# Second attention: the gate as a tanh, mask addition and row maximum in one VectorE instruction

**Profile.** One profiled execution on the slowest core, in us unless ns is written; L12 is line 12 of the kernel. 1 busy time (PEld: TensorE's weight loads), 2 busy tenths in 40 slices (PEclk: granted clock), 3 DMA queues, 4 the chain that ended last, 5 costly groups with the idle time before them and its releaser, 6 DMA issues.

```text
span 1586.2 us, 20700 instructions
## 1 busy us (share of the span) xinstructions
PE 1253.6 (79%) x7707; PEld 812.6 (51%) x7707; DVE 1114.3 (70%) x2379; ACT 786.2 (50%) x1291; POOL 244.4 (15%) x237
## 2 busy tenths in 40 slices
PE   2478888888445439999999767998998988987792
PEld 1235545544224424444444334767767867775671
DVE  5887777772787884666666688786786786715668
ACT  1155666556223226999999722343343343333550
POOL 3701111110002020000000112120111102102360
PEclk9999999999556757999999977999999999998995
DMA  7000000000000003343434100000000000000010
GB/s 201 1 1 1 1 1 1 1 1 1 0 0 1 11 4 127 130 151 131 152 132 144 40 1 1 1 1 1 1 1 1 1 1 1 1 1 27 28 54 26
DMA packets 29278, 54.87 MB, mean 35 GB/s; under 512 B 3598, under 2 KB 21307, under 8 KB 25083
## 3 DMA queue, kind: packets, MB, share of 16 engines
q1 hardware_dynamic: 29178, 53.56, 10.1%
HBM read 52.21 MB, written 1.31 MB: 34 GB/s over the span
## 4 chain that ended last, share of the span: by engine, by line
PE 59%; DVE 25%; issue 6%; ACT 5%; POOL 4%; SPq 0%; DMA 0%; POOLq 0%; DVEq 0%; ACTq 0%
PE psum L1922 10%; PE psum L1461 7%; DVE l_QA L544 5%; PE psum L1448 4%; PE psum L1450 4%; PE psum L1449 4%; PE psum L1903 3%; PE psum L1904 3%; PE psum L861 3%; PE psum L1870 2%; PE psum L1859 2%; PE psum L1860 2%; PE psum L1883 2%; PE psum L787 1%; PE psum L749 1%
## 5 line engine op out<-in xcount | busy, mean ns | idle before, releaser
L376 POOL TENSOR_TENSOR rstd<-ve,mhalf 128x2 f32<-128x2 f32 (+3 forms) x60 | 53.6, 894 | 1088.7 <-DVE ve L367 1088.6
L1807 ACT ACTIVATE l_PT<-psum 128x512 f32<-128x512 f32 x192 | 112.5, 597 | 191.5 <-PE psum L1904 189.0
L544 DVE TENSOR_REDUCE l_QA<-psum 128x1 f16<-128x512 f32 x256 | 168.0, 687 | 42.4 <-PE psum L787 41.4
L1922 PEld LDWEIGHTS psum<-l_V,l_PT 128*128 128x128 f32 x1536 | 182.2, 192 | 17.1 <-issue 10.0
L1922 PE MATMUL psum<-l_V,l_PT 128*128 128x65 f32 x1536 | 184.0, 271 | 0.0
L666 ACT ACTIVATE l_PT<-psum 128x1024 f32<-128x1024 f32 x128 | 130.8, 1029 | 64.9 <-PE psum L845 63.9
L1685 DVE TENSOR_REDUCE l_nm<-psum 128x1 f32<-128x768 f32 x128 | 118.3, 952 | 47.8 <-PE psum L1884 45.6
L1538 DVE SCALAR_TENSOR_TENSOR e_a<-e_v,e_cg 128x512 f32<-128x512 f32 x128 | 88.6, 692 | 84.6 <-ACT e_v L1504 84.6
L787 PE MATMUL psum<-l_KT,l_QT 128*128 128x512 f16 x256 | 102.2, 403 | 46.3 <-DVE l_QA L544 41.0
L1461 PE MATMUL psum<-e_a,e_wT 128*128 128x512 f32 x258 | 132.4, 596 | 0.0
L1903 PE MATMUL psum<-l_QHH,l_KHL 128*128 128x256 f16 x384 | 94.8, 276 | 18.4 <-ACT l_PT L1807 15.6
(11 more groups left out here) (388 smaller groups left out, 2460.3 us busy)
## 6 DMA issues: line engine op xcount, KB each, us to landing
e_C<-comb_rows SPq DMA_DIRECT2D x32, 1024.0 KB, 4.6
e_wn<-in_L_ffn_w SPq DMA_DIRECT2D x33, 128.0 KB, 2.0
l_m<-in_mask_Bx1xSxS_if SPq DMA_DIRECT2D x8, 512.0 KB, 3.8
e_wn<-in_L_ffn_w SPq DMA_DIRECT2D x33, 64.0 KB, 2.0
padb<-in_mask_BxS_ik SPq DMA_DIRECT2D x1, 1024.0 KB
out<-X SPq DMA_DIRECT2D x2, 512.0 KB, 3.2
X<-in_x SPq DMA_DIRECT2D x1, 896.0 KB, 11.3
Wkv<-in_L_xattn_Wkv SPq DMA_DIRECT2D x1, 512.0 KB
```

The lines of the kernel that those rows point to most:

```text
L544: dve.tensor_reduce(QA[:, u, n % QT, n // QT, NEGMAX:NEGMAX + 1], bk(4 + n % 2), AX.X, ALU.max, negate=True).then_inc(S["l0_max"], 1)
L1922: ins = pe.matmul(bk(2 + c % 2)[:, at:at + HD2 + 1], PT2[:, h % 2, t, j * P:(j + 1) * P], V2[:, u, t, h, :], start=(t == 0), stop=(t == KB ...
```

**Starting point.**

| what | value |
|---|---|
| median of 3 runs | 1582.92 us (1581.03 to 1583.16) |
| the profiled execution: its own time, its span | 1588.06 us, 1586.2 us |
| busy share of the span: PE, VectorE, ScalarE, GpSimd | 79%, 70%, 50%, 15% |
| start of the score matmuls (L1187) in passes 2 and 3 | 506.55 us, 522.33 us |
| end of the stage's last addition to X (L1140) | 551.87 us |
| 487 to 507 us: VectorE busy, PE busy, granted clock | 17.15 us, 10.94 us, 0.67 |
| 507 to 523 us: VectorE busy, PE busy, granted clock | 14.35 us, 9.98 us, 0.71 |
| 523 to 538 us: VectorE busy, PE busy, granted clock | 13.36 us, 7.21 us, 0.84 |
| 538 to 552 us: VectorE busy, PE busy, granted clock | 11.13 us, 9.04 us, 0.71 |

**Reference program.**

```python
def _L1_xattn_ref(query, key, value, mask, gate_w, gate_b):
    scores = jnp.einsum('bqd,bkd->bqk', query, key) / jnp.sqrt(d_k)
    valid = (mask != 0)[:, None, :] & causal[None, :, :]
    scores = jnp.where(valid, scores, -jnp.inf)
    row_valid = valid.any(axis=-1, keepdims=True)
    attn = jax.nn.softmax(jnp.where(row_valid, scores, 0.0), axis=-1)
    attn = attn * row_valid.astype(attn.dtype)
    attention_output = jnp.einsum('bqk,bkv->bqv', attn, value)
    gate = jax.nn.sigmoid(query @ gate_w.T + gate_b)
    return gate * attention_output

x = x + _L1_xattn_ref(_layernorm(x), ctx_1024, ctx_1024, mask_BxS2_ik1, L1_xattn_gate_w, L1_xattn_gate_b)
```

**Modification.** The masked scores are now stored negated: two instructions of VectorE, one for each half of 256 columns, compute -(scores + mask) and its minimum over the row, which is the negated maximum. The exponential reads them with the scale -S1. ScalarE takes tanh(z/2) where it took exp(-z), and VectorE makes the gate of it as 0.5 tanh(z/2) + 0.5, where it took 1/(1 + exp(-z)).

```diff
--- before.py
+++ after.py
@@ -1102,7 +1102,7 @@
                     pool.wait_ge(S["l1_bias"], 2 * i + u + 1)
                     mask(i + 1, u)
 
-        L1_OWN = 2 + 2 * (3 + 1) + 2 * 4 + 2
+        L1_OWN = 2 + 2 * (2 + 1) + 2 * 3 + 2
 
         def l1_vector(dve):
             def turn(own, i, last=False):
@@ -1112,8 +1112,10 @@
                 for u in range(2):
                     dve.wait_ge(S["l1_mask"], 2 * i + u + 1)
                     dve.wait_ge(S["l1_S"], 2 * i + u + 1)
-                    own.step(dve, dve.tensor_tensor(l1_s[:, u], bk(4 * u + 1).rearrange("p (t k) -> p t k", k=SQ), l1_mask[:, u], ALU.add))
-                    own.step(dve, dve.tensor_reduce(l1_nmax[:, u], l1_s[:, u], AX.X, ALU.max, negate=True))
+                    for j in range(QT):
+                        ins = dve.tensor_tensor_reduce(l1_s[:, u, j, :], bk(4 * u + 1)[:, j * SQ:(j + 1) * SQ], l1_mask[:, u, j, :],
+                                                       -1.0, 3e38, ALU.add, ALU.min, l1_nmax[:, u, j:j + 1])
+                    own.step(dve, ins)
                     own.step(dve, dve.tensor_scalar(l1_valid[:, u], l1_nmax[:, u], -0.5 * NEG1, None, ALU.is_lt))
 
                     dve.scalar_tensor_tensor(l1_bias[:, u], l1_nmax[:, u], S1, l1_valid[:, u], ALU.mult, ALU.mult).then_inc(S["l1_bias"], 1)
@@ -1126,8 +1128,7 @@
                     pair_normalise(dve, i + 1, 2 * B, l1_xn).then_inc(S["xn"], 2)
                 for u in range(2):
                     dve.wait_ge(S["l1_e"], 2 * i + u + 1)
-                    own.step(dve, dve.tensor_scalar(l1_e[:, u], l1_e[:, u], 1.0, None, ALU.add))
-                    own.step(dve, dve.reciprocal(l1_e[:, u], l1_e[:, u]))
+                    own.step(dve, dve.tensor_scalar(l1_e[:, u], l1_e[:, u], 0.5, 0.5, ALU.mult, ALU.add))
                     own.step(dve, dve.tensor_tensor(l1_rinv[:, u], l1_sum[:, u], l1_none[:, u], ALU.add))
                     own.step(dve, dve.reciprocal(l1_rinv[:, u], l1_rinv[:, u]))
                 for u in range(2):
@@ -1164,11 +1165,11 @@
                 for u in range(2):
                     act.wait_ge(S["l1_bias"], 2 * i + u + 1)
                     for j in range(QT):
-                        ins = act.activation(l1_p[:, u, j, :], l1_s[:, u, j, :], ACT.Exp, bias=l1_bias[:, u, j:j + 1], scale=S1,
+                        ins = act.activation(l1_p[:, u, j, :], l1_s[:, u, j, :], ACT.Exp, bias=l1_bias[:, u, j:j + 1], scale=-S1,
                                              accum_out=l1_sum[:, u, j:j + 1])
                     ins.then_inc(S["l1_p"], 1)
                     act.wait_ge(S["l1_z"], 2 * i + u + 1)
-                    act.activation(l1_e[:, u], l1_z[:, u], ACT.Exp, scale=-1.0).then_inc(S["l1_e"], 1)
+                    act.activation(l1_e[:, u], l1_z[:, u], ACT.Tanh, scale=0.5).then_inc(S["l1_e"], 1)
                 for u in range(2):
                     act.wait_ge(S["l1_pt"], 2 * i + u + 1)
                     act.activation(l1_pT[:, u], bk(4 * u)[:, 0:3 * P].rearrange("p (n q) -> p n q", q=P), ACT.Copy).then_inc(S["l1_pT"], 1)
```

**Outcome.** New time over old: 0.9915, so faster.

| what | before | after |
|---|---|---|
| median | 1582.89 us (1581.03 to 1583.16, 4 runs) | 1569.22 us (1567.90 to 1569.64, 4 runs) |
| ratio | | 0.9915, 95% interval 0.9898 to 0.9932 |
| the profiled execution: its own time, its span | 1588.06, 1586.2 us | 1567.90, 1566.1 us |
| first score matmul of the stage | 491.02 us | 487.14 us |
| last addition to X ends | 551.87 us | 529.87 us |

The kernel is faster by 10.8 to 16.1 us. The two profiled executions differ by 20.1 us, and that difference is not all the change's: 3.9 us of it lie before the stage, in code that is the same in both.

What follows compares the result with a forecast made beforehand. VectorE was taken to bound the second attention, with TensorE's score matmuls in the loop. Terms 10.6 + 1.6 + 2.4 + 0.7 = 15.3 us saved gave 1567.6 us, range 1561.5 to 1574.

Steps and rivals of the forecast that it cites:

- Reciprocal, three passes: Gate in the second attention's first three passes: dropping the 1753 ns reciprocal, twice a pass, saves 10.6 us; nothing hides it.
- Reciprocal, last pass: Gate in the last pass: the product then waits for the attend matmuls, so only 1.6 us are saved.
- Fused mask instruction: Mask addition and maximum fused: about 0.6 us per batch; second batches 2.4 us in four passes, first 0.7 in two.
- Slack and clock: Attend and transpose chain keeps about 0.25 us slack: up to 2 us lost; a shifted granted clock moves a few more.
- Table loads: ScalarE switching tanh and exponential tables: 16 loads, 20.5 us in series, ending at 1588 us; little weight, slower overall 0.03.

**Why the prediction was right in its total, and where a term was off.**

**Main cause.** The change made the kernel 10.8 to 16.1 us faster, and it is the gate that does it. Changing the gate alone (tanh on ScalarE, no wide reciprocal on VectorE) gave ratios of 0.9913 and 0.9918 in two comparisons, 13.0 to 13.8 us; the whole change gave 0.9915 and 0.9901. The wide reciprocal took 1753 ns twice a pass, on the chain from one pass's scores to the next, and doing it twice lengthened the passes before the last by 3.57 to 3.59 us each and the stage by 14.3 us. ScalarE's part earns nothing: its tanh takes the 0.40 us that the exponential took.

The stage, from its first score matmul to the end of its last addition to X, can be cut at two landmarks in each pass: the start of the second batch's masking and the end of its bias. Sums over the four passes, in us, one trace of each kernel and two of the whole change:

| stretch | before | whole change | whole change, again | gate alone | mask part alone |
|---|---|---|---|---|---|
| start of the scores to the second masking | 18.43 | 15.32 | 14.13 | 16.14 | 18.45 |
| second masking to the end of its bias | 7.23 | 4.68 | 4.65 | 7.21 | 4.70 |
| end of the bias to the next scores or the stage's end | 35.19 | 22.73 | 21.95 | 23.52 | 35.23 |
| the stage | 60.85 | 42.73 | 40.73 | 46.87 | 58.38 |

Of the 18.1 us that the stage lost, 12.5 lie behind the bias, where the wide reciprocal stood. The gate alone also shortened the first row by 2.3 us, although it changes no instruction there: the score matmuls ran faster.

**Reciprocal, three passes (forecast 10.6 us): right.** In the stretch behind the bias each of the three passes lost 3.56 or 3.57 us, 10.7 us together. The attend matmuls (softmax numerators times context), which in the second pass had ended 3.8 us before the product that needs them, still end 0.40 us before it; the reciprocal was hidden behind nothing.

**Reciprocal, last pass (forecast 1.6 us): right.** From the end of the second batch's bias to the end of the stage the trace had 7.50 us before (544.37 to 551.87) and has 5.74 after (524.13 to 529.87), 1.76 less. As foretold, the product now waits for the attend matmuls, 1.24 us. They were at much the same pace in both traces, 2.93 and 2.77 us; in the second trace of the whole change they took 1.60 us, and this stretch 4.96.

**Fused mask instruction (forecast 0.6 us a batch, 3.1 us in all): its price right, its worth over-sized for the time.** From its first start to the start of the next step the fused pair takes VectorE 0.81 us (491.90 to 492.71) where the addition and the maximum took 1.45 (511.29 to 512.74). For the second batches, forecast at 2.4 us, the second row of the table gives 2.5 us. For the first batches, forecast at 0.7 us, the fused pair alone gave nothing in the stage (18.45 us in the first row against 18.43): VectorE then waited for the second batch's scores in all four passes. In the first trace of the whole change they gave nothing in the first and third pass and 0.6 us each in the second and fourth, where the score matmuls ran faster and held VectorE back no longer. But fused alone, with the gate as before, the kernel took the same time: ratio 1.0000, at most 2.1 us faster, where the prediction counted 3.1. The step that failed is adding these microseconds to the time in full: 0.7 of them were not there with the old gate, and the 2.5 us that one trace shows in the stage did not show in the time; why not stays open. On top of the gate it was worth -0.2 us in one comparison and 2.6 in another, with overlapping intervals, so the times alone do not fix its worth.

**Slack and clock (up to 2 us lost, a few more from the clock).** The prediction gave the attend and transpose chain 0.25 us of slack against VectorE. The slack is not one number; it turns on TensorE's clock. In the passes before the last, with attend matmuls of 1.60 us, the second product came 1.1 us after their end; with 2.3 and 2.5 us, 0.4 and 0.2 us after it. With the gate alone changed they took 2.7 to 2.9 us, the second product started 0.03 to 0.05 us after their end, and some 0.6 us of the three passes' gain was lost. With 0.64 us less of VectorE in a pass, by leaving out the gate's multiply-add, the first two passes shrank by 0 and 0.2 us, at attend matmuls of 2.6 and 2.4 us, and the third by the full 0.64, at 1.6 us. The stage shrank by 18.1 us in the traces where the terms make 15.3. Most of the excess lies in the first row of the table, 3.1 us where 0.7 was counted. In the last pass, for one, this stretch was 4.75 us before and 2.94 after. Of the 1.8 us, 0.6 are the fused pair of the first batch; the first masking began 0.9 us sooner, after first score matmuls of 2.08 us before and 1.13 after, at the higher level of the clock. The same program, traced twice, had stages of 42.73 and 40.73 us, with a granted clock of 0.65 to 0.84 by pass in one and 0.78 to 1.00 in the other. Part of this goes with the gate: a pass's first score matmuls took 2.05 to 2.08 us in every pass of the three traces with the wide reciprocal (one of them with it done twice), and 1.13 to 1.19 us in at least two passes of each of the five traces without it. Before the scores of the second to fourth pass TensorE had been idle for 4.05 to 8.92 us with the reciprocal and for 0.31 to 1.77 us without it; behind the long pauses the clock was at the lower level every time. That the shorter pauses raised the clock is likely from this, but no run tests it by itself, and the prediction's sum had no term for it.

**Table loads (the named way to a slower kernel: tanh and exponential in different tables, 16 loads of 1.28 us).** They did not come: tanh and exponential alternate in each pass and no load stands between them. The Trainium skill, in ScalarE: Activation LUTs, section Table sets: the hidden batching unit, lists tanh beside exp in one set, and this trace agrees. The loads between stages take 1283 ns each in the trace. The Trainium skill, in ScalarE: Activation LUTs, section What ACT_TABLE_LOAD costs, measures the same 1283 ns for the load.

Total: forecast 1567.6 us, measured 1569.22 and, in a second comparison with its own runs of before (1580.22), 1565.99. The forecast ratio, 1567.6 to 1582.9 or 0.9903, lies within both intervals. That the total fits so closely is in part luck: the mask part gave less in the time than counted, the scores' stretch gave more in the stage than counted, partly by the clock, and the stage began up to 6.2 us apart in the eight traces (484.78 to 491.02 us) with the same code ahead of it.

**What to carry to other kernels.**

Look for a wide reciprocal on VectorE's chain: 1753 ns for 128x256 against 289 ns for a multiply-add of the same shape; a sigmoid by way of tanh needs only the latter, if tanh shares ScalarE's loaded table. Price each term by what waits for it, and do not expect a gain of 2 us in a stage to show in the time of a program whose own runs spread over 9 us (1579.11 to 1588.33 before). Slack against another engine is a number for one level of its clock; read it at both before counting on it. Before trusting the difference of two traces, cut both at the same landmarks: here 3.9 of 20.1 us lay ahead of the changed stage.

**What the runs showed of the hardware.**

- The combined addition and minimum ran as an instruction named CUSTOM_DVE_ANT_0, 414 to 425 ns for 128x256 fp32 with one source in PSUM, with an accumulator read of 82 ns; the next one started 0.34 to 0.35 us after it. A plain addition of that shape from PSUM took about 0.42 us, so the minimum costs little more than the read.
- In unchanged code, TensorE's granted clock turned between its two levels (1.2 and 2.4 GHz, 0.50 and 1.00 in the rows) at different moments in different executions. In the 50 us behind the stage TensorE was busy for 18.4 us, and the clock stood at 0.50 or 0.51 in every trace; the experts' first product came 57.3 to 57.7 us after the stage in four traces and 60.9 us in the other four, as the clock rose early in the six matmuls ahead of it or only after them (2.9 to 3.1 us, or 5.5 us for the six). The Trainium skill, in TensorE: Matmul & The Clock Gate, section What's actually happening, calls the slow level the default, which activity releases; these rows agree.
- The first attention, the same code in all, started its last product of softmax and values between 389.5 and 395.4 us in eight traces.
